# The bias row of a second layer, written into PSUM by ScalarE instead of multiplied in by TensorE

### Which function is being tuned?

```python
def mish(x):
    return x * jnp.tanh(jax.nn.softplus(x))
src, dst = (edge_index[0], edge_index[1])
edge_feat = jnp.concatenate([x[src], x[dst], edge_attr], axis=-1)
h = mish(edge_feat @ W1 + b1)
messages = mish(h @ W2 + b2)
agg = jax.ops.segment_sum(messages, dst, num_segments=x.shape[0])
...
```

### What does the change do?

ScalarE copies b2, which a DMA has spread over 128 partitions, into the PSUM bank of a second layer (one copy of 128x512 per tile, placed between the Exp of uA and the Exp of eB). The 12 products of the tile add to it; none of them has start=True, and TensorE waits for the copy where it waited for the bank's release. The product with ones is gone, and so are the tiles ones_r and b2_rows, two memsets and three VectorE instructions ahead of the loop. The signal "scattered" moves to the first product of the tile. The diff, without semaphore names and counts of constants:

```diff
@@ -91,8 +91,7 @@
         brow = sb("brow", [P, 7, D])
         w1c_hi = sb("w1c_hi", [P, D], f32r)
         w1c_lo = sb("w1c_lo", [P, D], f32r)
-        b2_rows = sb("b2_rows", [P, D], f32r)
-        ones_r = sb("ones_r", [P, P], f32r)
+        b2_bc = sb("b2_bc", [P, D])
         w2_hi = sb("w2_hi", [P, NT, D], f32r)
         w2_lo = sb("w2_lo", [P, NT, D], f32r)
         l2w1 = sb("l2w1", [P, NT, DH])
@@ -316,9 +314,7 @@
             eng.memset(ones[:, :], 1.0).then_inc(s["consts"], 1)
             eng.memset(zrow[:, :], 0.0).then_inc(s["consts"], 1)
             eng.memset(eps_c[:, :], EPS).then_inc(s["consts"], 1)
-            eng.memset(ones_r[:, :].bitcast(f32), 1.0).then_inc(s["consts"], 1)
-            eng.memset(b2_rows[:, :].bitcast(f32), 0.0).then_inc(s["consts"], 1)
-            eng.wait_ge(s["consts"], 7)
+            eng.wait_ge(s["consts"], 5)
             eng.affine_select(out=ident[:, :], in_=ident[:, :], compare_op=ALU.not_equal, fill=1.0, base=0,
                               pattern=[[-1, P]], channel_multiplier=1).then_inc(s["ident_done"], 1)
@@ -367,7 +363,7 @@
                                   ALU.mult).then_inc(s["att_rest"], 1)
             for half in range(2):
                 eng.dma_start(w1c_raw[half * DE:(half + 1) * DE, :], ins["L1_gnn_W1"][2 * D:2 * D + DE, :]).then_inc(s["w1c_in"], 16)
-                eng.dma_start(b2_raw[32 * half:32 * half + 1, :], ins["L1_gnn_b2"].rearrange("(a d) -> a d", a=1)).then_inc(s["b2_in"], 16)
+            eng.dma_start(b2_bc[:, :], spread("L1_gnn_b2")).then_inc(s["b2_in"], 16)
             for c in range(FT):
@@ -578,7 +574,17 @@
-            def step(n, q, first=True, split=True, second=True, finish=True):
+            def bias_row(n, p):
+
+                need(eng, s["mishB"], n - 1)
+                eng.activation(bank[2 + p][:, :], b2_bc[:, :], ACT.Copy).then_inc(s["biasedB"], 1)
+
+            eng.wait_ge(s["b2_in"], 16)
+            eng.wait_ge(s["qtab_taken"], NT)
+            bias_row(0, 0)
+            bias_row(1, 1)
+
+            def step(n, q, first=True, split=True, second=True, finish=True, bias=True):
                 p = q % 2
                 if first:
@@ -601,18 +607,20 @@
                     eng.activation(uA[:, p, :], uA[:, p, :], ACT.Ln, bias=1.0, scale=0.5).then_inc(s["logA"], 1)
                     eng.wait_ge(s["logA"], n + 1)
                     eng.activation(uA[:, p, :], uA[:, p, :], ACT.Exp, scale=-1.0).then_inc(s["recA"], 1)
+                if bias:
+                    bias_row(n - 2, p)
                 if second:
                     eng.wait_ge(s["preB"], n - 2)
                     need(eng, s["sqB"], n - 4)
                     eng.activation(eB[:, 1 - p, :], bank[3 - p][:, :], ACT.Exp).then_inc(s["expB"], 1)
             for n in range(8):
-                step(n, n % 4, split=n >= 1, second=n >= 3, finish=n >= 4)
+                step(n, n % 4, split=n >= 1, second=n >= 3, finish=n >= 4, bias=n >= 4)
             with eng.Fori(2, QUADS) as i:
                 for q in range(4):
                     step(4 * i + q, q)
             for n in range(T, T + 4):
-                step(n, n % 4, first=False, split=n == T, second=n < T + 3)
+                step(n, n % 4, first=False, split=n == T, second=n < T + 3, bias=n < T + 2)
             eng.wait_ge(s["agg_ready"], 1)
             for t in range(NT):
@@ -906,16 +914,15 @@
                 if p == 0:
                     eng.wait_ge(s["hiA"], n + 2)
                     eng.wait_ge(s["loA"], n + 2)
-                need(eng, s["mishB"], n - 1)
+                eng.wait_ge(s["biasedB"], n + 1)
                 to = bank[2 + p][:, :]
-                mm = eng.matmul(to, ones_r[:, :], b2_rows[:, :], start=True, stop=False)
-                if scattering:
-                    mm.then_inc(s["scattered"], 1)
                 for c in range(NT):
                     hi, lo = h_hi[:, k, c, p * P:(p + 1) * P], h_lo[:, k, c, p * P:(p + 1) * P]
-                    eng.matmul(to, hi, w2_hi[:, c, :], start=False, stop=False)
-                    eng.matmul(to, hi, w2_lo[:, c, :], start=False, stop=False)
-                    mm = eng.matmul(to, lo, w2_hi[:, c, :], start=False, stop=(c == NT - 1))
+                    mm = eng.matmul(to, hi, w2_hi[:, c, :], start=False, stop=False, skip_group_check=True)
+                    if scattering and c == 0:
+                        mm.then_inc(s["scattered"], 1)
+                    eng.matmul(to, hi, w2_lo[:, c, :], start=False, stop=False, skip_group_check=True)
+                    mm = eng.matmul(to, lo, w2_hi[:, c, :], start=False, stop=(c == NT - 1), skip_group_check=True)
                 mm.then_inc(s["preB"], 1)
             def scatter(n, q):
@@ -1249,11 +1255,6 @@
                                       ).then_inc(s["w2lo_done"], 1)
             eng.wait_ge(s["w1chi_done"], 1)
             eng.tensor_tensor(w1c_lo[:, :], w1c_raw[:, :], w1c_hi[:, :].bitcast(f32), ALU.subtract).then_inc(s["w1clo_done"], 1)
-            eng.wait_ge(s["b2_in"], 32)
-            eng.tensor_copy(b2_rows[0:1, :], b2_raw[0:1, :]).then_inc(s["b2_done"], 1)
-            eng.tensor_copy(b2_rows[32:33, :], b2_raw[32:33, :]).then_inc(s["b2_done"], 1)
-            eng.wait_ge(s["b2_done"], 2)
-            eng.tensor_tensor(b2_rows[32:33, :], b2_raw[32:33, :], b2_rows[32:33, :].bitcast(f32), ALU.subtract).then_inc(s["b2_done"], 1)
             def sum_ff(t):
                 eng.wait_ge(s["ff2_ready"], t + 1)
```

More of the change, by code:

```diff
@@ L125, in gnn_stack_kernel @@
         w1c_raw = mask[:, 0, :]
-        b2_raw = mask[0:33, 1, :]
         with ExitStack() as a:
@@ L179, in gnn_stack_kernel @@
             ln_stats ln_mv ln_log ln_rstd ln_nb h_ready hT_ready hT_taken hT_low
-            qkv_ready qkv_taken w2hi_done w2lo_done w1chi_done w1clo_done b2_done
+            qkv_ready qkv_taken w2hi_done w2lo_done w1chi_done w1clo_done
             s_ready s_masked s_max s_sub s_exp s_sum s_log s_rec att_ready att_rest av_done av_taken
@@ L185, in gnn_stack_kernel @@
             preA expA topA sqA logA recA mishA hiA loA
-            preB expB topB sqB logB recB mishB hotB scattered
+            biasedB preB expB topB sqB logB recB mishB hotB scattered
             agg_ready agg_taken u_ready u_x u_exp u_top u_sq u_log u_rec u_mish
@@ L937, in _ @@
             eng.wait_ge(s["w2lo_done"], NT)
-            eng.wait_ge(s["b2_done"], 3)
             eng.wait_ge(s["win_row"], 16)
```

### What did one profiled run look like?

How to read it: one execution, slowest core, us unless ns; L and a number is a source line. 1 busy time by engine, 2 the same in 40 slices (tenths; PEclk the granted TensorE clock), 3 DMA queues, 4 the chain that set the end, 5 groups by cost and what they waited for, 6 DMA issues and landing times.

```text
span 886.8 us, 13493 instructions
## 1 busy us (share of the span) xinstructions
PE 794.2 (90%) x3767; PEld 595.8 (67%) x3768; DVE 633.6 (71%) x1094; ACT 431.2 (49%) x838; POOL 330.4 (37%) x314
## 2 busy tenths in 40 slices
PE   7949989778789995899999999999999998779993
PEld 5737867555334742788888888888888643747672
DVE  6897626999865640699999998989898326335557
ACT  2313221223225221687878788878887325432232
POOL 2270040333305004776565666666640004420122
PEclk9979989888999997699999999999999989579997
DMA  9321130500220086776565555555542000000001
GB/s 245 127 64 59 59 122 1 190 1 1 63 91 0 1 292 192 152 157 131 116 124 118 121 116 119 117 125 118 118 89 70 4 0 19 0 1 0 0 0 48
DMA packets 41672, 74.70 MB, mean 84 GB/s; under 512 B 12723, under 2 KB 17227, under 8 KB 41262
## 3 DMA queue, kind: packets, MB, share of 16 engines
q0 software_dynamic: 18352, 46.24, 23.7%
q1 hardware_dynamic: 23294, 28.13, 10.0%
HBM read 66.75 MB, written 7.60 MB: 84 GB/s over the span
## 4 chain that ended last, share of the span: by engine, by line
PE 75%; DVE 14%; issue 4%; ACT 3%; DMA 1%; POOL 1%; DVEq 0%; ACTq 0%; SPq 0%; POOLq 0%
PE banks L681 10%; PE banks L917 7%; PE banks L918 7%; PE banks L916 7%; PE banks L929 7%; PE banks L710 7%; PE banks L687 3%; PE banks L894 3%; PE banks L945 3%; PE banks L688 3%; PE banks L689 3%; PE banks L911 2%; DVE smx L1162 2%; PE banks L899 2%; PE banks L900 2%
## 5 line engine op out<-in xcount | busy, mean ns | idle before, releaser
L397 POOL DMA_INDIRECT WA<-dst_table,idx_now x68 | 115.3, 1696 | 23.4 <-issue 20.1
L917 PE MATMUL banks<-w_lo,h_hi 128*128 128x512 f32 x272 | 108.0, 397 | 0.0
L916 PE MATMUL banks<-w_hi,h_hi 128*128 128x512 f32 x272 | 107.9, 397 | 0.0
L918 PE MATMUL banks<-w_hi,h_lo 128*128 128x512 f32 x272 | 107.9, 397 | 0.0
L710 PE MATMUL banks<-oh_cnt,oh_src 128*128 128x512 f32 x272 | 80.6, 419 | 16.0 <-DVE oh_cnt L1091 16.0
L388 POOL DMA_INDIRECT WA<-src_table,idx_now x68 | 73.2, 1077 | 36.9 <-POOL idx_now L384 26.4
L929 PE MATMUL banks<-oh,mB 128*128 x600 | 74.2, 269 | 0.9 <-issue 0.9
L929 PEld LDWEIGHTS banks<-oh,mB 128*128 128x128 f32 x600 | 72.6, 191 | 2.1 <-issue 1.9
L1288 DVE SCALAR_TENSOR_TENSOR mB<-uB,banks 128x512 f32<-128x512 f32 x68 | 46.8, 688 | 26.1 <-ACT uB L592 25.7
L710 PEld LDWEIGHTS banks<-oh_cnt,oh_src 128*128 128x128 f32 x272 | 47.7, 196 | 26.1 <-issue 14.3
L590 ACT ACTIVATE uB<-uB 128x512 f32<-128x512 f32 x68 | 43.1, 633 | 40.8 <-DVE uB L1310 40.8
(11 more groups left out here) (245 smaller groups left out, 1947.2 us busy)
## 6 DMA issues: line engine op xcount, KB each, us to landing
WA<-in_L_gnn_W SPq DMA_DIRECT2D x6, 1024.0 KB, 7.1
eaT<-eaT_dram SPq DMA_DIRECT2D x34, 128.0 KB
WA<-in_L_gnn_W POOLq DMA_DIRECT2D x4, 1024.0 KB, 9.2
eaT_dram<-eaT_out SPq DMA_DIRECT2D x3, 1280.0 KB, 4.5
WA<-in_L_gnn_Ws SPq DMA_DIRECT2D x3, 1024.0 KB, 15.5
WA<-in_edge_attr SPq DMA_DIRECT2D x2, 768.0 KB, 10.2
WA<-src_table,idx_now POOLq DMA_INDIRECT x68, 3.5
WA<-dst_table,idx_now POOLq DMA_INDIRECT x68, 4.7
```

The lines of the kernel that those rows point to most:

```text
L397: eng.indirect_dma_start(out=G[:, 2 * k + j, :], out_offset=None, in_=dst_table, in_offset=bass.IndirectOffsetOnAxis(ap=idx_now[:, k, 2 + ...
L916: eng.matmul(to, hi, w2_hi[:, c, :], start=False, stop=False)
L917: eng.matmul(to, hi, w2_lo[:, c, :], start=False, stop=False)
L918: mm = eng.matmul(to, lo, w2_hi[:, c, :], start=False, stop=(c == NT - 1))
```

### How fast was the old version?

| what | before |
|---|---|
| median of 3 runs (lowest to highest) | 883.74 us (883.23 to 885.55) |
| the profiled execution: its time, its span | 888.56 us, 886.8 us |
| busy share of the span: PE, PEld, DVE, ACT, POOL | 90%, 67%, 71%, 49%, 37% |
| busy in the 50 us from 550 to 600: PE, DVE, ACT, POOL | 50.00, 44.51, 41.86, 32.37 us |
| granted TensorE clock in that stretch | 1.00 |
| records of scatter products (L929), 8 for each round of four products | 600, that is 75 rounds for 68 tiles |

### What was predicted before the run?

A ScalarE and VectorE ring, nearly as long as TensorE's turn, was to become the limit once the copy lengthened it. Terms +32, -6 and about +0.5 us gave +26, taken as +25: 909 us, range 898 to 917.

### What happened to the run time?

Run time went up by 2.7%.

The changed kernel takes 909.1 us (906.67 to 909.79, 4 runs), beside 884.64 us for the kernel before on the same chip: a ratio of 1.0266, 95% interval 1.0239 to 1.0293, or 24.5 us more. The profiled execution has a span of 907.6 us (before: 886.8).

What follows compares the result with a forecast made beforehand.

Steps and rivals of the forecast that it cites:

- Removing the bias product from TensorE: Edge loop: TensorE's turn falls to 4.54 us, but it starts to wait because the ScalarE and VectorE ring becomes longer.
- the 20 us of 68 x 0.29: Edge loop: what removing TensorE's 0.29 us bias product in 68 tiles would give taken alone, 19.7 us.
- the ring through the Exp of eB: Edge loop, ScalarE and VectorE: Ln of uB to Exp of eB 2.97 us, clip, square, next Ln 1.86; 4.83 us, almost no slack.
- A ScalarE instruction in the ring: Bias copy between Exp of uA and Exp of eB: occupies ScalarE's queue 0.52 us, making the turn 5.35 us before slack.
- The slack of the ring through the Exp of eB: Edge loop, at the Exp of eB: perhaps 0.06 us, taken off the 5.35 us turn.
- A turn of "about 5.3 us": Edge loop: one turn per tile after the change, against 4.83 us before; over 68 tiles +32 us.
- The 7 tiles with a second scatter window: Edge loop: TensorE needed 0.9 us more in each, now worked off in its idle time; -6 us.
- The two copies ahead of the loop: Ahead of the edge loop: two copies and their wait, against three small VectorE copies less; about +0.5 us.
- The strongest counter-case: Edge loop: ScalarE's 0.3 us pauses absorb the copy, TensorE stays the limit at 4.54 us, 864 us; faster by over 0.3%: 0.07.

### Why was the prediction right, and which steps were off?

The main cause of the 24.5 us is where the copy stands in ScalarE's order. Ahead of the Exp of eB it is a link of a ring (Ln and Exp of uB, the split of h, Ln and Exp of uA, copy, Exp of eB on ScalarE; clip and square on VectorE; Ln of uB again) and each turn is one tile. An ordinary turn grew from 4.83 to 5.22 us. With the copy in that place the kernel took 909.1 us (884.64 before the change); with the same copy one instruction later, behind the Exp of eB, it took 883.08 us (887.26 for the kernel before beside it).

- Removing the bias product from TensorE was said to bring nothing by itself, though it held 0.29 us per tile on the chain. Right in what came out: with product and copy both gone (and b2 not added) the kernel took 879.75 us, 7.5 us less than the one before beside it, and not the 20 us of 68 x 0.29. An ordinary turn stayed at 4.82 us. The reason given was wrong, though. The forecast saw the ring through the Exp of eB as the one with almost nothing to spare; that ring had 0.12 us, and alone it would have let the turn fall to 4.71 us. The one that held it goes from the Exp of uA to VectorE's product mA and on to clip and square: 4.83 us before the change, 4.82 us with product and copy gone. The forecast did not look at it, and that it is as long as the turn forecast is luck.
- A ScalarE instruction in the ring was said to cost 0.52 us per turn. Right in kind and size: start to start, the copy holds the queue for 0.52 us. An idle copy between two SBUF tiles put in its place, with TensorE's bias product kept, gave 908.17 us, so neither the PSUM write nor TensorE's wait for it is the cause. That TensorE waits for the copy is a symptom.
- The slack of the ring through the Exp of eB was put at 0.06 us. This was too small. Before, the Exp of uA was followed by the Exp of eB after 0.59 us and that by the clip after 0.68; with the copy in between, the first step ahead of the copy and the last one behind the Exp of eB are 0.53 and 0.62 us. So the slack was 0.12 us, and a turn became 4.83 + 0.52 - 0.12 = 5.23 us, measured 5.22. Half of the slack was at the clip, which had waited for mA.
- A turn of "about 5.3 us" came out nevertheless, because of something that was not forecast: turns mostly alternate between 5.22 and 5.37 us (27 of the 63 turns of the full pipeline, all but the loop's last four, are long). In the long ones the clip takes 0.59 us on the chain instead of 0.44. The mean is 5.30 us (544.35 to 597.34 between products mB, ten turns). Two small errors cancelled, and the agreement with the forecast 909 us is closer than the reasoning earned.
- The 7 tiles with a second scatter window were said to cost TensorE 0.9 us each before, and this to vanish in its idle time, for 6 us back. Right in kind, too large: before, only four of them were followed by a turn near the full 0.9 us longer (5.53 to 5.67 us), 3.2 us in all; after the change the turns of the full pipeline are all between 5.22 and 5.40. The loop grew by 22.8 us, where (5.30 - 4.83) x 67 would be 31.5, so more than 6 us came back. The other 5.5 us lie in further turns above 4.83 us in the kernel before (up to 5.22 us, about 2.3 us in all) and mostly in the last turns of the loop, the last three of which took 14.0 us and not 15.2.
- The two copies ahead of the loop were said to cost about 0.5 us. No run shows this term. The first Ln of uB came at 373.4 us, 1.2 us later than before, but at 372.0 us with the same two copies and the later place in the loop.
- The strongest counter-case, that ScalarE's pauses absorb the copy, is true of another place in the order: behind the Exp of eB the copy left a pause of 0.33 us ahead of the Ln, where the kernel with no copy has 0.84, and the turn stayed at 4.82 us. In the place chosen the copy came between two links, and ScalarE's pauses did not shrink: about 0.7 us of a turn before (ahead of the Exp of eA and of the Ln), 0.73 to 0.89 after (all ahead of the Ln, where ScalarE waits for VectorE).

That the ring through mA holds the turn at 4.82 us when both product and copy are gone is read from the trace and was not tried by a run. Six instructions of VectorE back to back, then Ln and Exp of uB, also add up to 4.82 us in most turns, but in 17 of 63 they had 0.09 us to spare and the turn was no shorter.

### What carries over to other kernels?

A busy TensorE with no waits does not prove that it is the only limit: add up, start to start, one turn of each ring that crosses the engines, and compare it with TensorE's turn. Here TensorE's turn and the ring through mA both took 4.83 us and the ring through the Exp of eB 4.71, and relieving TensorE left the ordinary turn as it was. Look at what each instruction of a ring waited for last: the ring that the forecast named was not the one that held the turn. When work moves to an engine with idle time, what it costs is set by its place in that engine's order: ahead of the instruction that the others wait for, the 0.52 us copy lengthened the ordinary turn by 0.4 us, all but that ring's slack; one place later it left the turn at 4.82 us.

### What did the runs show of the hardware?

- TensorE's busy time says little of its spare time. With 0.29 us of product less per 4.82 us turn it was still busy 49.37 of 50 us, since one 128x512 product is shown as 0.39 us while the next starts after 0.23. The Trainium skill, "Perfetto Trace Analysis" (its opening note), says that matmul busy time is a bad metric because matmuls are pipelined; this trace agrees.
- The ScalarE copy of 128x512 took a median of 583 ns from SBUF to PSUM and 615 ns from SBUF to SBUF (the idle copy), yet both held the queue for 0.52 us. The Trainium skill, "ScalarE: Activation LUTs", section "Step-by-step: what each stage is for", states that ScalarE writes PSUM faster than SBUF; the durations agree, and the turn (5.22 and 5.23 us) gained nothing from it.
- In the changed kernel, from 400 to 680 us, the clip of eB (L1308) took 0.56 to 0.60 us in all 26 tiles in which it coincided with the second gather of GpSimd (L393), and 0.43 to 0.46 us in the other 27. The one-hot comparison (L1291) coincided with that gather 27 times: it took 0.69 to 0.81 us in 21 of them and 0.48 us in 6, as without it. In the kernel before, over the same stretch, the one-hot comparison coincided with the gather 17 times and took 0.48 us each time, and the clip 27 times and took 0.41 to 0.63 us. So coinciding is not enough to lengthen the instruction. The Trainium skill, "SBUF — State Buffer", section "Who interferes with whom", states that a `tensor_scalar` can, if its operands meet certain conditions, take the port pair that VectorE and GpSimd share, as an exclusive lock. Both instructions are `tensor_scalar`s, so the long ones are in keeping with it and the 0.48 us ones do not show it. No run here isolated the cause.
